# Writing out the sequence loop and moving a head pair's values matmuls to the end of the next step

## What was changed

All five engines that use `main_loop` get 32 sequences written out, so that waits hold constants and nothing branches back; the transfer queue's own loop stays. In TensorE's step the values of pair s-1 move from behind the scores to the end of the step, the transpose of the next unit's tokens (`turn_xu`) and the transpose of the previous unit's activations (`unit_turn`) stand behind the query and key projections, and the copy of pair s-2's heads is made by ScalarE one step later, ahead of the exponentials. ScalarE and VectorE split the transposed tokens (`split_xu`) earlier in their steps. The number of arithmetic instructions stays the same.

```diff
--- before.py
+++ after.py
@@ -395,13 +395,7 @@
 
         def main_loop(eng, sequence):
 
-            for i in range(FIRST_R // 2 + 1):
-                for par in range(2):
-                    sequence(i, par)
-            with eng.Fori(FIRST_R // 2 + 1, END_R // 2) as i:
-                for par in range(2):
-                    sequence(i, par)
-            for i in range(END_R // 2, B // 2):
+            for i in range(B // 2):
                 for par in range(2):
                     sequence(i, par)
 
@@ -757,11 +751,14 @@
                         qk_evac(b, s + 1)
                     elif not (is_int(b) and b == B - 1):
                         qk_evac(b + 1, 0)
+                    if not (is_int(b) and b == 0 and s < 2):
+                        heads_evac(*((b, s - 2) if s >= 2 else (b - 1, s - 2 + PAIRS)))
                     exps(b, s, 0)
                     if unit(b, s - 1).there:
                         evac_aT(unit(b, s - 1))
-                    if not (is_int(b) and b == 0 and s == 0):
-                        heads_evac(*((b, s - 1) if s else (b - 1, PAIRS - 1)))
+                    u = unit(b, s + 1)
+                    if s + 1 < STEPS and u.routed:
+                        split_xu(u)
                     if w13_at(b, s) is not None:
                         split_w13(w13_at(b, s), p_h)
                     if w2_at(b, s) is not None:
@@ -769,9 +766,6 @@
                     exps(b, s, 1)
                     if unit(b, s).there:
                         tanh(unit(b, s))
-                    u = unit(b, s + 1)
-                    if s + 1 < STEPS and u.routed:
-                        split_xu(u)
                     if unit(b, s - 2).routed:
                         weigh(unit(b, s - 2))
                     g = group_at(b, s, 1)
@@ -799,6 +793,7 @@
             qk_evac(0, 0)
             copy_logits(0)
             main_loop(act, sequence)
+            heads_evac(B - 1, PAIRS - 2)
             heads_evac(B - 1, PAIRS - 1)
 
 
@@ -868,7 +863,7 @@
             def turn_xu(u, b, s):
 
                 pe.wait_ge(xu_in[u.j % 2], 16 * ((u.r - u.j % 2) // 2 + 1) if is_int(u.r) else 8 * (u.r - u.j % 2) + 16)
-                pe.wait_ge(heads_ready, PAIRS * b + s)
+                pe.wait_ge(heads_ready, PAIRS * b + s - 1)
                 pe.transpose(p_o[:, L:L + P], xu[:, u.j % 2, :], ident[:, :]).then_inc(xuT_done, 1)
 
             def unit_in(u, par):
@@ -1009,10 +1004,6 @@
                         load_expert(u.r, u.j)
                     if out_u.routed and s < 2:
                         load_expert(out_u.r, out_u.j)
-                    if pair_before(b, s, 1):
-                        values(*pair_before(b, s, 1), u)
-                    if unit(b, s - 1).there:
-                        unit_turn(unit(b, s - 1), b, s)
                     if u.there:
                         unit_in(u, par)
                     if w2_at(b, s) is not None:
@@ -1025,6 +1016,10 @@
                         project_qk(b, s + 2, par)
                     elif not (is_int(b) and b == B - 1):
                         project_qk(b + 1, s + 2 - PAIRS, 1 - par)
+                    if nxt:
+                        turn_xu(nxt, b, s)
+                    if unit(b, s - 1).there:
+                        unit_turn(unit(b, s - 1), b, s)
                     if s % 2 and s + 1 < STEPS:
                         project_v(b, (s + 1) // 2, par)
                     elif s % 2 and not (is_int(b) and b == B - 1):
@@ -1032,10 +1027,10 @@
 
                     if pair_before(b, s, 2):
                         out_projection(*pair_before(b, s, 2))
-                    if nxt:
-                        turn_xu(nxt, b, s)
                     if out_u.there:
                         unit_out(out_u, b, s)
+                    if pair_before(b, s, 1):
+                        values(*pair_before(b, s, 1), nxt)
                     g = group_at(b, s, 1)
                     if g is not None:
                         turn_xn(g, b, s)
@@ -1336,6 +1331,8 @@
                         split_w13(w13_at(b, s), p_h)
                     if u.there:
                         unit_product(u, expert)
+                    if s + 1 < STEPS and unit(b, s + 1).routed:
+                        split_xu(unit(b, s + 1))
 
                     invert_denom(b, s)
                     if u.there:
@@ -1343,8 +1340,6 @@
                     scale_values(b, s)
                     if u.there:
                         unit_gate(u)
-                    if s + 1 < STEPS and unit(b, s + 1).routed:
-                        split_xu(unit(b, s + 1))
                     if u.there:
                         unit_linear(u)
                     g = group_at(b, s, 1)
```

## The computation

```python
def attention(x):                                   # x: (32, 256, 128), normalised
    q = jnp.einsum('bld,hdk->bhlk', x, Wq) + bq[None, :, None, :]      # 16 heads, DK = 64; k, v alike
    scores = jnp.einsum('bhqd,bhkd->bhqk', q, k) / math.sqrt(dk)
    attn = jax.nn.softmax(scores + mask, axis=2)
    out = jnp.einsum('bhqk,bhkd->bhqd', attn, v)
    return out.transpose(0, 2, 1, 3).reshape(B, L, -1) @ Wc + bc
def ffn(xt):                                        # xt: (8192, 128)
    scores = jax.nn.softmax(xt @ gate_w.T)
    idx = jax.lax.top_k(scores + gate_b, 2)[1]      # cw: the two chosen scores, else 0
    h1 = jnp.einsum('td,efd->etf', xt, w1) + b1[:, None, :]
    h3 = jnp.einsum('td,efd->etf', xt, w3) + b3[:, None, :]
    y = jnp.einsum('etf,edf->etd', swiglu(h1 * h3), w2) + b2[:, None, :]
    sh = swiglu((xt @ sw1.T + sb1) * (xt @ sw3.T + sb3))
    return jnp.einsum('te,etd->td', cw, y) + sh @ sw2.T + sb2
xn = _layernorm(x)
return x + attention(xn) + ffn(xn)
```

## Where the time went without the edit

| what | value |
| --- | --- |
| time, median of 3 runs | 1325.42 us (1321.72 to 1325.7) |
| profiled execution: span | 1322.0 us |
| its own time | not listed apart from the span; the three timed runs stand above |
| TensorE busy, matmul / weight load | 1164.7 us (88%) / 966.6 us (73%) |
| VectorE, ScalarE, GpSimd busy | 1009.0 (76%), 935.2 (71%), 634.0 us (48%) |
| instructions | 36557 |
| chain that ended last, by engine | PE 42%, DVE 23%, issue 15%, POOL 8%, ACT 6% |

### One profiled run, no edit

One profiled execution on the slowest core, in us unless ns is written; L12 is line 12 of the kernel. 1 busy time (PEld: TensorE's weight loads), 2 busy tenths in 40 slices (PEclk: granted clock), 3 DMA queues, 4 the chain that ended last, 5 costly groups with the idle time before them and its releaser, 6 DMA issues.

```text
span 1322.0 us, 36557 instructions
## 1 busy us (share of the span) xinstructions
PE 1164.7 (88%) x9266; PEld 966.6 (73%) x9267; DVE 1009.0 (76%) x4415; ACT 935.2 (71%) x3587; POOL 634.0 (48%) x669
## 2 busy tenths in 40 slices
PE   1899897858889999898998989989898998989996
PEld 1778686747678778786887878778787887878874
DVE  4767968737668778787887878788787887878863
ACT  2777566646667777677777777777787777877774
POOL 1333387777765535444445444535454444544300
PEclk9989899988989989999999999999999999999998
DMA  9677240001112212222221214222121221122221
GB/s 211 198 242 221 75 122 7 12 13 28 23 30 38 34 29 27 31 31 33 30 34 26 34 28 98 33 31 34 26 33 29 34 33 31 27 30 32 31 63 17
DMA packets 93853, 70.69 MB, mean 53 GB/s; under 512 B 19959, under 2 KB 86974, under 8 KB 93406
## 3 DMA queue, kind: packets, MB, share of 16 engines
q0 software_dynamic: 38208, 23.38, 14.3%
q1 hardware_dynamic: 47150, 41.45, 10.6%
q10 hardware_dynamic: 8320, 4.19, 1.2%
HBM read 42.33 MB, written 35.03 MB: 59 GB/s over the span
## 4 chain that ended last, share of the span: by engine, by line
PE 42%; DVE 23%; issue 15%; POOL 8%; ACT 6%; SPq 2%; DVEq 2%; DMA 1%; POOLq 0%; ACTq 0%
PE p_o L970 8%; PE p_s L943 8%; POOL slots_dram L593 6%; DVE masked_s L1241 5%; ACT probs L722 4%; PE p_acc L980 4%; DVE hb L1277 3%; DVE vs L1263 3%; PE p_qk L809 2%; DVE hgl L1279 2%; PE p_qk L811 2%; PE p_qk L810 2%; PE p_t L904 2%; PE p_h L809 2%; PE p_h L810 2%
## 5 line engine op out<-in xcount | busy, mean ns | idle before, releaser
L722 ACT ACTIVATE probs<-masked_s,neg_max 128x256 f32<-128x256 f32 (+1 forms) x1024 | 455.7, 448 | 168.8 <-DVE neg_max L1241 167.8
L1241 DVE CUSTOM_DVE_ANT_0 masked_s<-p_s,mask 128x256 f32<-128x256 f32 (+1 forms) x1024 | 305.7, 354 | 104.5 <-PE p_s L943 48.7
L627 POOL DMA_INDIRECT sum_dram<-yu,slot x144 | 228.4, 1586 | 238.2 <-ACT yu L751 192.5
L970 PE MATMUL p_o<-probs,vs 128*64 128x256 f32 (+1 forms) x2048 | 228.9, 346 | 62.2 <-DVE vs L1263 35.0
L612 POOL DMA_INDIRECT xu<-xn_dram,slot x144 | 151.7, 1053 | 225.5 <-POOL slot L606 62.5
L943 PE MATMUL p_s<-qk 64*128 64x256 f32 (+1 forms) x2048 | 239.7, 353 | 0.5 <-DVE neg_max L1241 0.3
L711 ACT ACTIVATE qk<-p_qk,bqk 128x256 f32<-128x256 f32 x512 | 213.4, 472 | 27.5 <-issue 24.1
L970 PEld LDWEIGHTS p_o<-probs,vs 128*64 128x64 f32 x2048 | 127.0, 138 | 141.1 <-DVE vs L1263 47.8
L943 PEld LDWEIGHTS p_s<-qk 64*128 64x128 f32 x2048 | 178.6, 188 | 35.6 <-issue 3.7
L722 ACT ACTIVATION_READ_ACCUMULATOR probs<-masked_s,neg_max 128x1 f32 x1024 | 194.2, 190 | 0.0
L1277 DVE TENSOR_TENSOR hb<-p_h,b 128x512 f32<-128x512 f32 x208 | 143.3, 689 | 60.6 <-PE p_h L811 55.4
(11 more groups left out here) (158 smaller groups left out, 2426.8 us busy)
## 6 DMA issues: line engine op xcount, KB each, us to landing
xnT_dram<-xnT SPq DMA_DIRECT2D x32, 256.0 KB, 3.2
xT<-xnT_dram SPq DMA_DIRECT2D x30, 256.0 KB, 2.7
xg<-in_L_attn_source SPq DMA_DIRECT2D x16, 256.0 KB, 4.2
xs<-in_L_attn_source ACTq DMA_DIRECT2D x8, 512.0 KB, 5.9
xn_dram<-xg SPq DMA_DIRECT2D x16, 256.0 KB, 4.0
sum_dram<-yout POOLq DMA_DIRECT2D x32, 128.0 KB
xu<-xn_dram,slot POOLq DMA_INDIRECT x144, 2.6
sum_dram<-yu,slot POOLq DMA_INDIRECT x144
```

The costliest lines, as they stand in the source:

```text
L627: pool.indirect_dma_start(out=sum_dram[:, :], out_offset=bass.IndirectOffsetOnAxis(ap=slot[:, u.j, 0:1].bitcast(U32), axis=0), in_=yu[:, u ...
L722: ins = act.activation(probs[:, p % 2, hh, cols], masked_s[:, p % 2, hh, cols], ACT.Exp, bias=neg_max[:, p % 2, hh, kt:kt + 1], scale=-1.0 ...
L970: ins = pe.matmul(p_o[rows, kt * P:L], vs[:, p % 2, kt, rows], probs[:, p % 2, hh, QOFF[kt]:QOFF[kt] + QCOLS[kt]], start=(kt == 0), stop=( ...
L1241: ins = dve.tensor_tensor_reduce(out=masked_s[:, p % 2, hh, cols], in0=p_s[hh][:, cols], in1=mask[:, 0:QCOLS[kt]], scale=-SCALE, scalar=-M ...
```

## Timing with the edit

Slower: a run takes 1.6% more time than it did.

The changed kernel takes 1344.8 us (median of four runs, 1342.59 to 1348.72) against 1324.18 us before: a ratio of 1.0165, 95% interval 1.0133 to 1.0198. It is 1.65% slower; 1274 us with a range of 1252 to 1302 had been forecast. The profiled execution spans 1340.9 us.

The account below looks back on a forecast made before the run. The prediction took TensorE to set the loop's pace, busy 88% of the span. From 1325 us it took 41 us for the loop's turns and 10 us for the values' wait, giving 1274 us, range 1252 to 1302.

Parts of the forecast that it names:

- The turns of the loop: Between loop iterations: a turn costs 4.07 us, and writing out the ten turns removes 41 us.
- The values' wait: Values matmuls waiting 23.9 us in 804 us for VectorE's split of gathered tokens: about 10 us are won.
- all other moves: The remaining moves of the reordered step: they cancel out, so nothing is added to the sum.
- The way to the other side: 144 routed steps: TensorE stalls 0.4 us more each, 58 us, plus written-out issue time; near 1340 us, chance of slower 0.09.

## Looking back

### Why the prediction was right about the loop and wrong about the sign

The main cause: the reordering of the step, with the values matmuls at its end, cost about 70 us, more than the 49 us that writing out the loop won. With the loop written out alone the kernel took 1275.1 us; with the reordering added it took 1344.8 us. The largest part that a run shows is VectorE's late split of the gathered tokens, for which the values now wait in even steps: 37 us.

- **The turns of the loop: right.** The prediction took a turn as the difference of two sequences, 41.27 less 37.2 us, times ten: 41 us. Measured alone, writing out the loop won 49 us (0.9636, interval 0.9575 to 0.9697). Ten sequences with a turn are longer than their neighbours by 45 us in all, since some turns cost more than the one that was read (3.3 to 7.0 us); the other 4 us lie in the first eight sequences, outside of the loop. The turn stops VectorE and ScalarE for 2.5 to 3.6 us with nothing to wait for, and the trace shows 6 packets on an instruction queue in the 10 us around one, against none in the 17 us after it. The Trainium skill, page "Runtime: NRT & Kernel Launch", section "Instruction fetch mechanics", says that a taken branch to a target outside of the fetched window stalls until a DMA has fetched it, and that sequential code is fetched ahead. The trace agrees on both, with those packets and with 37.3 us a sequence in straight-line code. It doesn't show which engine a packet is for.
- **The values' wait: wrong, and the step that failed.** The prediction took the 24 us in 804 us that the values waited for VectorE's split of the gathered tokens, expected 10 of them back from the reordering, and put all other moves at nothing. The wait in steps 3, 5 and 7 was won, 0.3 to 0.5 us each, but the even steps got 0.5 to 1.3 us longer: 2.4 us a sequence and, over the whole kernel, 70 us lost instead of 10 won (with the reordering alone and the loop kept 1379.0 us, 55 us lost, by a single time). The prediction saw that the split would have only an output projection and an expert product to hide behind, and priced it by the old wait. It didn't ask where the split stands in VectorE's queue: in even steps behind the bias of the value projection (0.68 us) and the expert product (0.68 and 0.42 us), so that the values stood 0.90 us. With the split put ahead of the product in even steps alone, the kernel took 1308.1 us: 37 of the 70 us are that order. Nor did the other moves cancel out: another 14 us came back when the transpose of the activations and ScalarE's copy of it were put earlier.
- **Why the wait couldn't be hidden any more.** Before, 0.8 us of values stood between a step's scores and all that follows, and gave VectorE and ScalarE time to use those scores. At the end of the step they stand behind everything that the other engines deliver in it. ScalarE's copy of the transposed activations is behind exponentials that need this step's scores, so step 0 became a chain of its own. Transposing earlier changed little (1302.5 us); with ScalarE's copy ahead of the exponentials too, step 0 fell from 4.52 to 4.10 us and the kernel took 1293.9 us. That the values were the cover is read from the order in the traces and fits these runs; no run put the values back alone.
- **The way to the other side: named, and too weak.** The prediction gave 0.4 us in each of 144 routed steps, near 1340 us, a chance of 0.09. Its 58 us came near the 70 that were measured, though not in its way: the 72 even ones among them lost about 1.05 us each, the odd ones gained about 0.4 us each, and written-out code added nothing.
- **What stays open.** 18.8 us remain between the kernel with these three moves, 1293.9 us, and the one with only the loop written out, 1275.1 us. By the two traces the first eight sequences take 15 us of them (355.4 against 340.0 us from the first scores on). In all five kernels with the reordered step these sequences take 353 to 359 us, so none of the later moves won anything there. From the latter to the former kernel, TensorE's listed waits in them grow from 48 to 56 us and its busy time from 292 to 299 us, and no single wait accounts for it: waits for VectorE and ScalarE ahead of transposes and projections grow, while that for the scaled values falls from 15.1 to 1.3 us. No run tested what costs these 15 us, nor what the later copy of the heads costs.

### What to carry to other kernels

A loop's turn is a cost of its own that a trace shows as idle time without a releaser on several engines at once; measure it as one period with it less one without. Work that needs nothing from the current step is cover: before it is moved to the end, list for each wait behind which it will stand at what time the producer's queue gets there, in each kind of step, and not how long the old wait was. Two parts of a change with separate sums can be won one by one: here the first alone is 3.6% faster and both together are 1.65% slower.

### What the runs showed of the hardware that was not expected

Sequences 9 to 29 in straight-line code, some 33,000 instructions in all for the kernel, ran at 37.3 us each, within 0.1 us of those inside the loop without a turn. A loop's turn was no fixed sum: 3.3 to 7.0 us in the kernel before, and some 3 to 4 us with the reordered steps, where the engines' waits around it are others.
